# A decoder layer with 32 experts: the experts' rows scattered to their tokens and loaded in whole tiles, in place of stores and 20 gathers

### What does this kernel compute?

```
C  = ceil(1.25 * T / E)            # T = 1024 tokens, E = 32 experts: C = 40
scores = sigmoid(x @ router_w.T);  topk_idx, topk_w = best 4 of 32 experts (from the 3 best of 8 groups)
order the (token, k) pairs by expert; the first C of each expert are kept ("slots"), the others dropped
Xp = x[slots_token].reshape(E, C, d)
Y  = (silu(Xp @ W_gate) * (Xp @ W_up)) @ W_down
out = zeros(T, d).at[slots_token].add(Y * slots_w)
out + shared_expert(x)
```

### What does the change do?

Tiles 0 to 5 (`SCATTERED` = 6) now come back by a scatter, tiles 6 and 7 by `mix`.

- A DRAM tensor `token_parts` has four rows of 256 for each of 768 tokens, 3.1 MB. SP fills it with zeros by 12 stores of 256 KB, behind the zeros for `expert_rows`.
- `slot_weights` on DVE also works out, for each slot, the row `4 * token + k` (eight instructions in place of three). Unused slots get a number out of bounds, and rows of tiles 6 and 7 are out of bounds too; such rows are not written.
- After each group's copy to `ybuf` POOL issues two indirect DMAs, one for each pair (128 rows of 1 KB), 16 in all. The 8 stores and `expert_out` are gone.
- When the last group's products are done and all 16 scatters have landed, SP loads the parts, one DMA of 512 KB per tile (4 KB a partition), six in all, to region_a. The 20 gathers are gone.
- DVE combines two tiles at a time, the instructions of the two alternating: 24 in place of 20. `FINISH` is combine 0 and 1, mix 6, combine 2 and 3, mix 7, combine 4 and 5.
- The one-hot matrices are 256 columns wide, not 384. In `r_slots` two DVE instructions that made the gather's indices are gone.
- `ORDER` has the same 828 steps in another order nearly throughout.

```diff
+NZ_PARTS = (NT - 2) * TOPK * D // 512
+MIXED = (6, 7)
+FINISH = ("combine", 0), ("mix", 6), ("combine", 2), ("mix", 7), ("combine", 4)
+FINISHED = (0, 1, 6, 2, 3, 7, 4, 5)
+NOWHERE = 1048576.0
...
-    steps += [("gather", t) for t in range(NT) if t not in MIXED]
...
+        chosen_by = reg_r[:, 1600:1600 + 2 * TOPK * NPAIR].rearrange("p (m i k) -> p m i k", m=2, i=NPAIR)
+        wsel = reg_r[:, 1760:1760 + 4 * NPAIR].rearrange("p (m i) -> p m i", m=4)
+        parts = reg_a[:, 0:SCATTERED * TOPK * D].rearrange("p (t m) -> p t m", t=SCATTERED)
...
+            pz = parts_dram.rearrange("(p a) d -> p (a d)", p=P)
+            for i in range(NZ_PARTS):
+                sp.dma_start(pz[:, 512 * i:512 * (i + 1)], zeros).then_inc(sg["parts_zeroed"], 16)
...
-                if (e - NHOME) % XG == XG - 1:
-                    store_outputs((e - NHOME) // XG)
-            for i in range(2, NG_E):
-                store_outputs(i)
+            wait_filled(sp, ("dn", NG_E - 1))
+            sp.wait_ge(sg["parts_scattered"], 16 * NPAIR)
+            pv = parts_dram.rearrange("(t p k) d -> t p (k d)", p=P, k=TOPK)
+            for t in range(SCATTERED):
+                sp.dma_start(parts[:, t, :], pv[t]).then_inc(ld_parts[t], 16)
...
                     if b == 1 and i0 == 0:
                         act.wait_ge(sg["xp_zeroed"], 16 * NZ)
+                        act.wait_ge(sg["parts_zeroed"], 16 * NZ_PARTS)
...
-                    yield link(v.tensor_scalar(slotf[:, 3, :], sl, float(SLOTS - 1), None, ALU.min))
-                    v.scalar_tensor_tensor(gath[:, tt, :].rearrange("p j k -> p (j k)"),
-                                           tif[:].rearrange("p j k -> p (j k)"), float(XR - CAP), slotf[:, 3, :],
-                                           ALU.mult, ALU.add)
+                    yield None
...
+                    v.tensor_tensor(ranked, sel, c_(C_I32, TOPK).rearrange("p (o k) -> p o k", o=1
+                                                                           ).broadcast_to([P, NPAIR, TOPK]), ALU.mult)
                     yield link(v.tensor_tensor(sel, sel, meta[:, :, 1:1 + TOPK], ALU.mult))
-                    yield link(v.tensor_reduce(wsel[:, TOPK, :], sel, AX.X, ALU.add))
+                    v.tensor_reduce(wsel[:, 1, :], ranked, AX.X, ALU.add)
+                    yield link(v.tensor_reduce(wsel[:, 0, :], sel, AX.X, ALU.add))
+                    v.scalar_tensor_tensor(wsel[:, 2, :], meta[:, :, 0], float(TOPK), wsel[:, 1, :], ALU.mult, ALU.add)
+                    yield link(v.tensor_scalar(wsel[:, 3, :], wsel[:, 0, :], 0.0, NOWHERE, ALU.is_le, ALU.mult))
+                    v.tensor_tensor(part_row[:], wsel[:, 2, :], wsel[:, 3, :], ALU.add
+                                    ).then_inc(sg["part_rows_ready"], 1)
...
+                    added = {}
                     for k in range(TOPK):
+                        for t in (t0, t0 + 1):
+                            if k == 0:
+                                dve.wait_ge(ld_parts[t], 16)
+                            yield added.get(t)
+                            ins = v.scalar_tensor_tensor(xres[:, t, :], parts[:, t, k * D:(k + 1) * D],
+                                                         wtok[:, t, k:k + 1], xres[:, t, :], ALU.mult, ALU.add)
...
+                elif kind == "down":
+                    g, = a
+                    if g == 0:
+                        pool.wait_ge(sg["part_rows_ready"], 1)
+                        pool.wait_ge(sg["parts_zeroed"], 16 * NZ_PARTS)
+                    wait_emptied(pool, ("dn", g))
+                    for i in range(XG // 2):
+                        nc.gpsimd.indirect_dma_start(
+                            out=parts_dram, out_offset=bass.IndirectOffsetOnAxis(
+                                ap=part_row[:, 2 * g + i:2 * g + i + 1], axis=0),
+                            in_=ybuf(g)[:, i * D:(i + 1) * D], in_offset=None,
+                            bounds_check=SCATTERED * P * TOPK - 1, oob_is_err=False
+                        ).then_inc(sg["parts_scattered"], 16)
```

Two stretches of `ORDER` behind the step `tail`, before and after, of which the text speaks:

```diff
-r_choose.2+4 x_smooth.3 x_smooth.3+1 r_weights.2 x_smooth.3+2 x_scale.3 r_weights.2+1 s_gate.0 s_up.0 s_silu.0
-r_weights.2+2 x_back.3 r_weights.2+3 x_back.3+1 r_weights.2+4 x_back.3+2 r_weights.2+5 r_pos.2 scatter.2.0
-r_slots.2 s_gate.1 s_mul.0 x_back.3+3 x_qscale.3 r_slots.2+1 r_slots.2+2 s_down.0 x_round.3 r_slots.2+3
-x_round.3+1 r_slots.2+4 scatter.2.1 x_qT.3 x_mm.3
+r_choose.2+1 r_choose.2+2 r_choose.2+3 x_smooth.3 x_smooth.3+1 x_smooth.3+2 x_scale.3 r_choose.2+4 r_weights.2
+r_weights.2+1 r_weights.2+2 s_gate.0 s_up.0 x_back.3 r_weights.2+3 x_back.3+1 s_silu.0 x_back.3+2 x_back.3+3
+r_weights.2+4 r_weights.2+5 r_pos.2 scatter.2.0 x_qscale.3 s_gate.1 s_mul.0 x_round.3 x_round.3+1 r_slots.2
+r_slots.2+1 r_slots.2+2 s_down.0 s_add.0 x_qT.3 x_mm.3
...
-r_weights.3+3 r_weights.3+4 r_weights.3+5 r_pos.3 r_slots.3 r_slots.3+1 s_up.3 s_silu.3 r_slots.3+2 r_slots.3+3
-s_add.2 r_slots.3+4 s_down.3 s_mul.3 s_add.3 scatter.3.0
+r_weights.3+2 r_weights.3+3 r_weights.3+4 r_weights.3+5 r_pos.3 r_slots.3 r_slots.3+1 r_slots.3+2 r_slots.3+3
+r_slots.3+4 s_gate.3 s_up.3 s_silu.3 scatter.3.0 s_down.3 s_mul.3 s_add.2
```

More of the change, by code:

```diff
@@ L98 @@
[L98 to L102, removed]
@@ L153 @@
[L153 to L156 removed]
+latT.0 prepM.0 prepM.1 latT.1 q.0.0 rope.0.0 q.1.0 rope.1.0 prepM.2 prepM.3 rope.0.1 qT.0.0 qT.1.0 q.0.1
+attention scores.0 scores.1 q.1.1 ln1_stats.1 ln1_stats.1+1 qT.0.1 prepM.4 norm.0 ln1_norm.1 norm.0+1 hT.2 wx.0
@@ new lines @@
+x_smooth.1 norm.39 norm.39+1 scatter.0.2 q.5.3 x_smooth.1+1 probsT.37 x_smooth.1+2 x_scale.1 norm.40 qT.4.3
+scores.41 scatter.0.3 scores.42 probsT.38 x_back.1 x_back.1+1 norm.41 scatter.0.4 x_back.1+2 pv.18 x_back.1+3
+x_qscale.1 rope.5.3 norm.40+1 norm.41+1 x_round.1 x_round.1+1 probsT.39 scatter.0.5 q.6.0 scatter.0.6 qT.5.3
+scores.43 rope.6.0 x_qT.1 norm.42 norm.42+1 probsT.40 probsT.41 wx.2 norm.43 norm.43+1 x_mm.1 x_tanh.1 x_gate.1
+q.7.0 x_gate.1+1 scores.44 scores.45 qT.6.0 x_gate.1+2 pv.19 x_gate.1+3 x_smooth2.1 x_smooth2.1+1 x_smooth2.1+2
@@ new lines @@
+probsT.51 pv.24 scatter.1.0 x_stats.2+1 norm.53+1 pv.25 scatter.1.1 norm.54 norm.54+1 qT.7.2 probsT.52 probsT.53
+x_norm.2 rope.6.3 x_T.2 scores.55 x_T.2+1 scores.56 x_smooth.2 x_smooth.2+1 x_smooth.2+2 x_scale.2 norm.55
+norm.56 norm.55+1 q.7.3 qT.6.3 scores.57 x_back.2 x_back.2+1 x_back.2+2 x_back.2+3 x_qscale.2 probsT.54 rope.7.3
+norm.56+1 x_round.2 x_round.2+1 pv.26 probsT.55 pv.27 norm.57 x_qT.2 scores.58 probsT.56 scatter.1.2 x_mm.2
+x_tanh.2 qT.7.3 norm.57+1 scores.59 x_gate.2 x_gate.2+1 x_gate.2+2 probsT.57 norm.58 scatter.1.3 scatter.1.4
@@ new lines @@
+norm.59 scores.60 x_gate.2+3 norm.58+1 x_smooth2.2 x_smooth2.2+1 x_smooth2.2+2 x_scale2.2 norm.60 scatter.1.5
+norm.59+1 norm.60+1 scatter.1.6 scores.61 wx.3 x_back2.2 x_back2.2+1 probsT.58 x_back2.2+2 x_qscale2.2
+scatter.1.7 pv.28 wx.3+1 scores.62 norm.61 x_round2.2 scores.63 norm.62 x_round2.2+1 probsT.59 norm.61+1 x_qT2.2
+probsT.60 norm.62+1 pv.29 x_mm2.2 x_mm2.2+1 r_stats.2 r_stats.2+1 probsT.61 norm.63 norm.63+1 wx.3+2 y_first.6
+probsT.62 probsT.63 pv.30 r_norm.2 r_T.2 pv.31 y_first.7 tail y_last.6 y_last.7 y_add.6 y_add.7 x_stats.3
@@ new lines @@
+r_slots.2+1 r_slots.2+2 s_down.0 s_add.0 x_qT.3 x_mm.3 r_slots.2+3 x_tanh.3 x_gate.3 x_gate.3+1 r_slots.2+4
+x_gate.3+2 x_gate.3+3 s_silu.1 x_smooth2.3 x_smooth2.3+1 x_smooth2.3+2 s_up.1 s_mul.1 s_gate.2 x_scale2.3
+x_back2.3 scatter.2.1 scatter.2.2 scatter.2.3 scatter.2.4 x_back2.3+1 x_back2.3+2 s_down.1 scatter.2.5
+scatter.2.6 x_qscale2.3 x_round2.3 x_round2.3+1 s_silu.2 s_add.1 x_qT2.3 x_mm2.3 scatter.2.7 x_mm2.3+1 x_mm2.3+2
+r_stats.3 s_up.2 r_stats.3+1 r_norm.3 r_T.3 r_logit.3 s_mul.2 s_down.2 r_groups.3 r_groups.3+1 r_groups.3+2
@@ L157 @@
+r_groups.3+3 r_groups.3+4 r_groups.3+5 r_groups.3+6 r_best.3 r_best.3+1 r_best.3+2 r_best.3+3 r_best.3+4
+r_best.3+5 r_best.3+6 r_choose.3 r_choose.3+1 r_choose.3+2 r_choose.3+3 r_choose.3+4 r_weights.3 r_weights.3+1
+r_weights.3+2 r_weights.3+3 r_weights.3+4 r_weights.3+5 r_pos.3 r_slots.3 r_slots.3+1 r_slots.3+2 r_slots.3+3
+r_slots.3+4 s_gate.3 s_up.3 s_silu.3 scatter.3.0 s_down.3 s_mul.3 s_add.2 scatter.3.1 scatter.3.2 s_add.3
+scatter.3.3 scatter.3.4 scatter.3.5 scatter.3.6 scatter.3.7
 """
```

163 lines of the change are left out of this document (59 added, 104 removed).

### What did one profiled run look like?

One profiled execution on the slowest core, in us unless ns is written; L12 is line 12 of the kernel. 1 busy time (PEld: TensorE's weight loads), 2 busy tenths in 40 slices (PEclk: granted clock), 3 DMA queues, 4 the chain that ended last, 5 costly groups with the idle time before them and its releaser, 6 DMA issues.

```text
span 411.9 us, 6582 instructions
## 1 busy us (share of the span) xinstructions
PE 330.9 (80%) x1992; PEld 230.7 (56%) x1992; DVE 267.6 (65%) x1078; ACT 174.4 (42%) x544; POOL 106.2 (26%) x148
## 2 busy tenths in 40 slices
PE   1799999799989888997888987697864934997960
PEld 1455665466866556765556756465653723555850
DVE  2347776565598888988988886845866720436332
ACT  1325576576357664566653465620322000442000
POOL 3121222311020120153510153210162060001772
PEclk9999999999999999999999998889899775999995
DMA  7992490020000000000000003500000005383452
GB/s 263 348 395 85 141 389 10 0 79 2 2 0 2 2 0 2 1 14 25 13 0 2 0 4 112 169 33 0 2 3 21 2 1 133 109 302 111 121 140 89
DMA packets 17670, 32.16 MB, mean 78 GB/s; under 512 B 4313, under 2 KB 11092, under 8 KB 16996
## 3 DMA queue, kind: packets, MB, share of 16 engines
q1 hardware_dynamic: 15140, 28.51, 20.2%
q0 software_dynamic: 2496, 3.25, 3.2%
HBM read 26.62 MB, written 8.84 MB: 86 GB/s over the span
## 4 chain that ended last, share of the span: by engine, by line
PE 38%; DVE 26%; issue 13%; POOL 9%; ACT 7%; DMA 4%; another core or an unknown queue 1%; DVEq 0%; POOLq 0%; ACTq 0%; SPq 0%
PE psum L549 29%; PE psum L558 9%; POOL expert_rows L1594 4%; DVE region_t L1184 2%; DMA region_b<-expert_out,slot_gather 2%; DVE bn_stats L1085 2%; POOL region_b L1608 1%; DVE region_t L1182 1%; POOL rstd L1556 1%; DVE region_t L1173 1%; ACT region_t L947 1%; DVE region_t L1192 1%; ACT region_r L893 1%; DMA x_residual<-in_x_dram 1%
## 5 line engine op out<-in xcount | busy, mean ns | idle before, releaser
L549 PE MATMUL psum<-region_h,region_b 128*128 128x256 f32 (+1 forms) x352 | 75.1, 351 | 3.8 <-DVE region_b L1496 2.4
L549 PE MATMUL psum<-region_c,region_h 128*128 128x512 f32 x128 | 60.5, 596 | 1.0 <-DVE w_folded_out L1148 0.9
L549 PEld LDWEIGHTS psum<-region_h,region_b 128*128 128x128 f32 x352 | 53.6, 194 | 12.5 <-issue 4.2
L945 ACT ACTIVATE region_t<-region_t,neg_max 128x128 f32<-128x128 f32 x64 | 25.7, 402 | 75.6 <-DVE neg_max L1184 72.8
L1568 POOL TENSOR_TENSOR q_chunk<-q_chunk,q_rope_tmp 128x256 f32<-128x256 f32 x32 | 24.1, 752 | 98.1 <-DVE q_chunk L1163 98.1
L1594 POOL DMA_INDIRECT expert_rows<-h_moe,slot_scatter x32 | 32.4, 1011 | 20.2 <-DVE slot_scatter L1433 11.9
L558 PE MATMUL psum<-consts,region_t 128*128 128x128 f32 x192 | 33.1, 282 | 5.0 <-DVE region_t L1192 3.0
L558 PEld LDWEIGHTS psum<-consts,region_t 128*128 128x128 f32 x192 | 23.3, 143 | 20.0 <-issue 13.3
L549 PEld LDWEIGHTS psum<-region_c,region_h 128*128 128x128 f32 x128 | 22.7, 190 | 18.6 <-issue 16.7
L1608 POOL DMA_INDIRECT region_b<-expert_out,slot_gather x20 | 20.5, 1024 | 43.5 <-DMA expert_out<-region_h 37.7
L947 ACT ACTIVATE region_t<-region_t,neg_max 128x256 f32<-128x256 f32 x64 | 31.7, 495 | 0.0
(11 more groups left out here) (188 smaller groups left out, 622.2 us busy)
## 6 DMA issues: line engine op xcount, KB each, us to landing
region_a<-in_experts_dram SPq DMA_DIRECT2D x17, 384.0 KB, 5.8
region_b<-in_experts_dram SPq DMA_DIRECT2D x10, 384.0 KB, 9.4
region_a<-in_fold_dram SPq DMA_DIRECT2D x3, 1152.0 KB, 12.9
expert_out<-region_h SPq DMA_DIRECT2D x8, 256.0 KB, 2.6
region_c<-in_experts_dram SPq DMA_DIRECT2D x5, 384.0 KB
expert_rows<-region_g SPq DMA_DIRECT2D x10, 132.5 KB, 10.8
region_h<-expert_rows SPq DMA_DIRECT2D x5, 256.0 KB, 4.2
region_b<-in_fold_dram SPq DMA_DIRECT2D x1, 1152.0 KB, 16.1
```

Of the source, the lines that this page charges most:

```text
L549: return nc.tensor.matmul(out_, lhsT, rhs, start=first, stop=last)
L945: nc.scalar.activation(pr[:, 0:P], pr[:, 0:P], ACT.Exp, bias=nmax[:, hn, 0:1], scale=-1.0, accum_out=sums[:, hn, 0:1])
```

### How fast was the old version?

| | |
|---|---|
| median of 3 runs | 416.17 us (415.88 to 416.91) |
| profiled execution | 413.83 us |
| its span, first to last instruction | 411.9 us |
| PE busy | 330.9 us (80%) |
| DVE busy | 267.6 us (65%) |
| ACT / POOL busy | 174.4 / 106.2 us |
| DMA moved | 32.16 MB, mean 78 GB/s |

### What happened to the run time?

Change in run time: -3.8%.

The changed kernel took 399.12 us (median of 4 runs, 398.11 to 401.45) against 416.02 us for the kernel before (4 runs, 412.1 to 416.91): ratio 0.9619, 95% interval [0.9543, 0.9696]. The forecast was 404.5 and the range began at 400.7, so the direction was right and the size too small.

A forecast was written before the change was run, and what follows sets the result against it. The prediction took POOL's issuing of 20 gathers one after another to bound the 34.4 us behind the experts. The return's 9.7 us plus the order's 2.0 made 11.7, from median 416.17 to 404.5; range 400.7 to 409.6.

The forecast's parts named there:

- What bounds the kernel, and what goes: Behind the experts: POOL issuing 20 gathers one by one bounds 34.4 us; stores, gathers and their waits go.
- the remote wait: DVE's wait for the last mix, part of 7.8 us, which the profile calls remote; 5.39 us in the chain.
- Scatters and landing: Behind each group's copy on POOL: 1.30 us a scatter, last start at 380.84, landing 2.15 us later at 382.99.
- Loads: SP's loads of parts after the landing: first at 383.08, second tile landed at 388.2, last at 394.2.
- Combines: At the end on DVE, which bounds it: 23 steps of 0.484 us, 11.13 us, plus two mixes of 0.34 each.
- Mixes: PE's one-hot mixes: 0.28 us a matrix at 256 columns, done before their turns on DVE, so covered.
- The order behind `tail`: Steps from tail to the last scatter, reordered: 1.1, 0.45 and 0.5 us, together 2.0 us sooner.
- Attention 0: Attention's 64 heads in the new order: gain or loss taken as 0, since PE stays near its bound.
- rival C: The new order helps attention too, two to four us of its idle time: 401 to 402.5 us; chance 0.12.
- rival A: Rows come back late through slower scatters, landings or loads: 406.5 to 409.5 us; chance 0.22.
- B: The mixes bind at the end, both taking 12.9 us on PE: 410.5 us; chance 0.05.
- D: Slower than before, attention losing time in every head in the new order: from there 417 to 419 us; chance 0.05.

The follow-up runs named there:

- combine_by_tile: The changed kernel with each tile's combines linked one behind the other, in place of two tiles alternating: 401.17 us, ratio 0.9687.
- order_only: The kernel before with the changed kernel's order of steps, gathers and mixes as before: 410.48 us, ratio 0.9897.
- tail_order_only: The kernel before with the new order of steps only from the step tail on: 411.25 us, ratio 0.9945.
- before_gather_a: The kernel before with the gathers' buffer in region_a instead of region_b: 413.91 us, ratio 1.0007.

### Why was the prediction off, step by step?

- *What bounds the kernel, and what goes*: right. POOL's 20 gathers were the bound, and 10.4 to 11.5 us go with them. In the profile that the sum started from, some 1.8 us of the end were the late mix and not the gathers: the remote wait that the text could not fit. The sum dropped it unseen with the rest of the old end, so it is part of the 9.7 and of the 11.4 measured against that profile.
- *Indices*: `part_row` was ready at 355.26; forecast 357.8, less 2.0 for the order 355.8. It held up the first group's scatters by 0.7 us, and that was covered, as predicted.
- *Scatters and landing*: last start predicted at 380.84, less 2.0 for the order 378.84; measured 378.73. The landing was 2.22, forecast 2.15. That the start agrees to 0.1 us is in part luck: the expert scatters came 0.5 us sooner than forecast and the experts' stage took 0.6 longer; the pickup was 0.77, not 0.85, and the step 1.28, not 1.30.
- *Loads*: the first at 381.02, forecast 381.08. Two tiles were there after 4.91 us (385.93 - 381.02), forecast 5.1. The fit that the Trainium skill, "DMA: Bandwidth & Descriptors", section "Anatomy of one DMA", gives for DMAs issued by GpSimd had made it 4.4 for these, which SP issued: the rate from the earlier trace rows was the nearer. The last load was issued at 383.5 and took 7.8 us to land, the longest of the six, so the last tile was there at about 391.3, and the last two tiles' turn on DVE came at 392.54: DVE did bound the end, with 1.2 us to spare.
- *Combines*: this is the step that failed, a term of the sum that was mis-sized in a mechanism that was right. It priced 23 steps at 0.484 us and the two mixes at 0.34 each, 11.8 us together, "(0.45 and 0.51 are the ends)"; from 385.93 to the end of the last combine at 395.78 it was 9.85, 2.0 less, with a step of 0.394, outside both ends. Duration was taken for the distance between starts. In these rows only linked instructions keep at least their duration apart (0.51 in the earlier trace rows, 0.49 to 0.50 in `combine_by_tile`). The earlier trace rows had the hint: twelve one-hots in 4.76 us, 0.397 each, though their single durations are longer than that (433 ns even at 256 columns in the profile after). Without that error the profiled span would have been forecast at 398.2; it was 398.0.
- *Mixes*: covered. Their matrices took 4.24 us for twelve, 0.353 each, not 0.28: scaling by columns was wrong, 384 to 256 saved 0.044 us. It cost nothing.
- *Zeros*: 0, shown by doubling them.
- *The order behind `tail`*: 2.0 predicted, 2.5 in the first pair. Of its parts, `x_round.3+1` gained 1.7 us, not 1.1 (the last row below, 299.34 before), and the rest 0.8.
- *Attention 0*: about 1.5 us of gain by 24 runs, so rival C was probably true in part (it wanted 2 to 4). It was left at zero because it could not be summed.
- *The base*: 416.17 was the median of three runs. The medians of three later groups of the same kernel were 413.69 to 415.23, some 2 us less, and the profiled execution from which the sum was made took 413.83. Of the 5.4 us between 404.5 and 399.1 this is the largest part beside the 2.0 of the combines. Another 1.4 us lies in the changed kernel's first four runs, with a mean of 399.5 where the twelve later ones have 400.9; whether that is chance or the chip, these runs don't tell. As a difference of means the change brought 15.8 us in the first eight runs, 13.9 and 13.2 in the later groups; the forecast was 11.7, and 13.7 with the right step for the combines. With both put right, the base and the combines, the forecast would have been 400.6. The parts one by one, 11.4 for the returns, 2.5 and 1.5 for the order, make 15.4, and 13.6 without the 1.8 of the late mix; whether the runs without a profile had late mixes, nothing shows.

DVE in order of time behind `tail`, the three rows that answer to the earlier trace rows:

```profile
290.71 0.16 DVE L1230 TENSOR_SCALAR smooth<-smooth 128x2 f32<-128x2 f32 x1
...
295.05 0.18 DVE L1250 RECIPROCAL smooth<-smooth 128x4 f32<-128x4 f32 x1
...
297.66 0.69 DVE L1258 TENSOR_SCALAR q_bf<-region_r 128x1024 bf16<-128x1024 f32 x1
```

Rivals A, B and D are refuted: the landing was 2.22 us and the scatters' step 1.28; DVE waited for no mix; no order of steps made attention slower. Of the lock between DVE and POOL that rival A named there is no trace either: the four indirect DMAs that ran beside the one-hots (370.78 to 375.02) took 0.97 to 0.99 us, the other twelve 0.97 to 1.07.

### What carries over to other kernels?

A row that says "mean ns of one" prices an instruction that stands alone or is linked to its neighbour; for a run of independent ones take the length of a run, less one duration, over the count less one. Where a queue of small indirect DMAs stands behind the last product, put them, as scatters, beside the products: they took the same 1.3 us each, but only the last four of sixteen started behind ACT's last copy, and these with their landing left 7.1 us on the path (373.88 to 381.02), where the gathers' 19 steps alone had 25.3. And before an absolute time is forecast, ask how far the median of three runs may lie from that of thirty.

### What had not been expected of the hardware

- DVE's combines and POOL's products in SBUF don't add up: with POOL at work a combine took 741 ns in the mean of seven, without it 473 to 484, and POOL's first product took 1.34 us where its last took 0.97.
- The time of one and the same kernel goes with the mean granted clock of its execution. Over 16 runs of the changed kernel, clocks 0.937 to 0.966, each 0.01 of clock went with 1.3 us less (correlation -0.80); over 43 of the kernel before, 0.935 to 0.956, with 1.8 us less (-0.62). The changed kernel's first four runs had a mean clock of 0.957 and a mean time of 399.5 us, the twelve later ones 0.944 and 400.9. At 0.945 the two fits give 413.9 and 400.8 us, 13.1 us between them. Whether the clock makes the time, or the idle stretches make both, these runs don't tell.
- The stores of `expert_out` let the first gather go 3.05 us after ACT's last copy in two profiles (the kernel before and `order_only`) and 4.7 in two others (`tail_order_only` and `before_gather_a`). With scatters in their place SP's first load went 2.28 or 2.29 us after the last scatter's start in all of ten profiles.
